# Batch three's load-backs put ahead of the big output copy in one queue, and expert five's rows turned and evicted two blocks sooner

## The diff under test

Before, SyncE issues the two load-backs and, later, the two stores of batch three, and ScalarE issues the 768 KB copy. After, SyncE issues the two load-backs and behind them the copy, and ScalarE issues the two stores. In unit 10's up stage, expert five's rows are turned after block 2 instead of block 4, and VectorE evicts them after the first hidden pair is split, instead of after the third.

```diff
@@ SyncE
             for t in range(TB):
                 i = NT - TB + t
                 sp.dma_start(x_sb[:, i, :], acc_rows[i * P:(i + 1) * P, :]).then_inc(base_in[t], 16)
-            for t in range(TB):
-                i = NT - TB + t
-                sp.wait_ge(acc_free, KD * (LAST - 1) + t + 1)
-                sp.dma_start(out_d[i], x_sb[:, i, :]).then_inc(stored, 16)
+            rest = S * (B - 1)
+            sp.dma_start(out_rows[0:rest, :], acc_rows[0:rest, :]).then_inc(stored, 16)
             sp.wait_ge(stored, 16 * (TB + 1))
@@ ScalarE
             gelus(last)
-            act.wait_ge(added[E - 1], 16 * CH)
-            rest = S * (B - 1)
-            act.dma_start(out_rows[0:rest, :], acc_rows[0:rest, :]).then_inc(stored, 16)
+            for t in range(TB):
+                i = NT - TB + t
+                act.wait_ge(acc_free, KD * (LAST - 1) + t + 1)
+                act.dma_start(out_d[i], x_sb[:, i, :]).then_inc(stored, 16)
@@ TensorE
                 up(u + 2, between={} if is_shared(u) else
-                   {4: lambda: expert_rows(u), 6: slot_weights} if u == NQ0 else {4: lambda: expert_rows(u)})
+                   {4: lambda: expert_rows(u), 6: slot_weights} if u == NQ0 else
+                   {2 if u == LAST - 2 else 4: lambda: expert_rows(u)})
@@ VectorE
                     split_hidden(u + 2, p)
-                    if p == 2 and u > NQ0:
+                    if p == (0 if u == LAST - 2 else 2) and u > NQ0:
                         expert_rows(u)
```

## The program it belongs to

```
x = x + tanh(g_xattn) * xattn(layernorm(x), ctx_2048)
xt = layernorm(x).reshape(T, D)                  # T = 1024, D = 256, H = 1024, R = 32
p, i = top_k(softmax(xt @ gate_w), 2)
for each expert e, for at most cap = 160 rows of each choice:
    h = gelu(buf[e] @ w1[e] + b1[e])
    y = h @ w2[e] + b2[e] + gelu(buf[e] @ wd[e]) @ wu[e]
out = sum over the two choices of p * y[its row]
sh = gelu(xt @ sw1 + sb1) @ sw2 + sb2 + gelu(xt @ swd) @ swu
return x + tanh(g_ffn) * (out + 0.2 * sh)
```

## Where the time went without the edit

| what | before |
|---|---|
| time, median of 3 | 238.19 us (238.1 to 239.25) |
| time of the profiled execution | 238.26 us |
| its span | 236.5 us |
| PE busy | 220.2 us (93%) |
| DVE busy | 183.3 us (78%) |
| ACT busy | 146.2 us (62%) |
| POOL busy | 99.2 us (42%) |
| indirect additions to acc_rows, 24 | 44.9 us, mean 1870 ns |
| copy out<-acc_rows, 768 KB, issue to landing | 4.8 us |
| load-backs x_sb<-acc_rows, 2 of 128 KB, issue to landing (median) | 3.5 us |
| stores out<-x_sb, 2 of 128 KB, issue to landing (median) | 2.4 us |

### Its profile

One profiled execution on the slowest core, in us unless ns is written; L12 is line 12 of the kernel. 1 busy time (PEld: TensorE's weight loads), 2 busy tenths in 40 slices (PEclk: granted clock), 3 DMA queues, 4 the chain that ended last, 5 costly groups with the idle time before them and its releaser, 6 DMA issues.

```text
span 236.5 us, 4477 instructions
## 1 busy us (share of the span) xinstructions
PE 220.2 (93%) x1674; PEld 210.9 (89%) x1674; DVE 183.3 (78%) x385; ACT 146.2 (62%) x297; POOL 99.2 (42%) x94
## 2 busy tenths in 40 slices
PE   5786998999998999999998999999999999999991
PEld 3465887999998999999988999999999999999991
DVE  2989989998958698869949996894985977965431
ACT  3599969843585594585457575765865855803730
POOL 3240502300068997041001878585540630728520
PEclk9999999999999999999999999999999999999999
DMA  6798101148434405911903938739449248284362
GB/s 217 259 218 227 49 3 44 44 162 261 160 98 106 177 0 144 353 40 35 343 12 75 325 70 241 227 44 306 137 43 345 30 59 329 25 211 47 33 155 100
DMA packets 26124, 34.02 MB, mean 144 GB/s; under 512 B 4492, under 2 KB 22854, under 8 KB 26056
## 3 DMA queue, kind: packets, MB, share of 16 engines
q1 hardware_dynamic: 21016, 26.67, 35.4%
q0 software_dynamic: 3968, 5.25, 13.3%
q10 hardware_dynamic: 1120, 1.84, 2.3%
HBM read 28.77 MB, written 6.55 MB: 149 GB/s over the span
## 4 chain that ended last, share of the span: by engine, by line
PE 43%; DVE 23%; DMA 17%; POOL 5%; ACT 5%; issue 5%; SPq 1%; POOLq 1%; DVEq 0%; ACTq 0%
PE ps L743 13%; PE ps L745 12%; PE ps L744 12%; DMA w_raw<-in_L_ffn_w_dram 8%; POOL acc_rows L718 5%; DVE w_lo L1218 4%; DMA acc_rows<-y_sb,tok_idx 4%; DMA gates<-in_g_ffn_dram 3%; DMA x_sb<-acc_rows 2%; PE ps L955 1%; PE ps L940 1%; DVE power L1137 1%; DVE x_sb L1273 1%; DVE xgt_lo L1282 1%; DVE cq_t L1344 1%
## 5 line engine op out<-in xcount | busy, mean ns | idle before, releaser
L462 ACT ACTIVATE gl<-ps,bias_t 128x320 f32<-128x320 f32 (+1 forms) x96 | 48.5, 510 | 47.3 <-PE ps L745 47.0
L718 POOL DMA_INDIRECT acc_rows<-y_sb,tok_idx x24 | 44.9, 1870 | 61.5 <-DVE y_sb L1296 47.7
L1254 DVE TENSOR_TENSOR h_lo<-gl,h_hi 128x640 fp32r<-128x640 f32 (+1 forms) x48 | 37.2, 779 | 6.9 <-ACT h_hi L447 5.7
L705 POOL DMA_INDIRECT xg<-x_rows,tok_idx x24 | 27.6, 1148 | 33.9 <-DVE tok_idx L1354 19.4
L743 PE MATMUL ps<-xgt_hi,w_hi 128*128 128x320 f32 x128 | 40.4, 316 | 1.3 <-DVE xgt_lo L1282 1.3
L745 PE MATMUL ps<-xgt_hi,w_lo 128*128 128x320 f32 x128 | 39.6, 309 | 0.0
L744 PE MATMUL ps<-xgt_lo,w_hi 128*128 128x320 f32 x128 | 39.6, 309 | 0.0
L1252 DVE CAST h_hi<-gl 128x640 fp32r<-128x640 f32 x32 | 16.3, 509 | 17.5 <-ACT gl L462 17.3
L1218 DVE TENSOR_TENSOR w_lo<-w_raw,w_hi 128x1024 fp32r<-128x1024 f32 x20 | 23.6, 1217 | 5.1 <-ACT w_hi L407 5.1
L743 PEld LDWEIGHTS ps<-xgt_hi,w_hi 128*128 128x128 f32 x128 | 24.1, 188 | 1.8 <-DVE xgt_lo L1282 1.8
L407 ACT ACTIVATE w_hi<-w_raw 128x1024 fp32r<-128x1024 f32 x20 | 20.2, 1052 | 6.7 <-DMA w_raw<-in_L_ffn_w_dram 6.4
(11 more groups left out here) (204 smaller groups left out, 614.3 us busy)
## 6 DMA issues: line engine op xcount, KB each, us to landing
w_raw<-in_L_ffn_w_dram SPq DMA_DIRECT2D x16, 1024.0 KB, 7.0
w_raw<-in_L_ffn_sw_dram SPq DMA_DIRECT2D x4, 1024.0 KB, 7.3
x_sb<-in_x_dram SPq DMA_DIRECT2D x4, 256.0 KB, 4.9
ctx_sb<-in_ctx_dram ACTq DMA_DIRECT2D x4, 256.0 KB, 5.4
x_rows<-x SPq DMA_DIRECT2D x4, 256.0 KB, 2.1
acc_rows<-x_sb SPq DMA_DIRECT2D x4, 256.0 KB, 4.5
wu_raw<-in_L_ffn_wu_dram SPq DMA_DIRECT2D x3, 256.0 KB
out_dram<-acc_rows ACTq DMA_DIRECT2D x1, 768.0 KB, 4.8
```

The costliest lines, as they stand in the source:

```text
L462: act.activation(gl[par][:, f, 0:n], src[:, 0:n], ACT.Gelu, bias=bias_t[:, c:c + 1]).then_inc(gelu_done, 1)
L705: pool.indirect_dma_start(out=xg[0:n, (e % 2) * CH + c, :], out_offset=None, in_=x2_rows[:, :], in_offset=bass.IndirectOffsetOnAxis(ap=tok ...
L718: pool.indirect_dma_start(out=acc_rows[:, :], out_offset=bass.IndirectOffsetOnAxis(ap=tok_idx[0:n, col:col + 1], axis=0), in_=y_sb[0:n, e ...
L1254: dve.tensor_tensor(lo, src, hi.bitcast(f32), ALU.subtract).then_inc(h_split, 1)
```

## On the chip

The edit saved 0.91% of the run time.

| what | before | after |
|---|---|---|
| time, median of 20 runs each | 238.28 us (236.88 to 239.98) | 236.43 us (235.15 to 237.46) |
| ratio after to before | | 0.9909, 95% interval 0.989 to 0.9929 |
| time of the profiled execution | 238.26 us | 236.22 us |
| its span | 236.5 us | 234.4 us |
| POOL busy | 99.2 us | 97.3 us |

The account below looks back on a forecast made before the run. The load-backs bound the kernel before, TensorE's end after: 231.54 plus 0.05 wait, 0.48 VectorE and 2.13 store give a span of 234.2 us, 2.3 less; 238.19 - 2.3 = 235.9 us, range 235.3 to 237.1.

Parts of the forecast that it names:

- the load-backs, not TensorE, set the end before: At the kernel's end, VectorE's last instruction idles 2.88 us for the load-back and begins at 233.89 us.
- TensorE's end plus eviction and store: Kernel's end after the change: 231.54, plus 0.05 wait, 0.48 VectorE and 2.13 store give 234.2 us, 2.3 off the span.
- 4 us pass down the chain of experts five, six and seven: GpSimd's additions: expert five's rows evicted 4 us sooner, so load-backs start near 224.5 us instead of 228.39.
- the new queues alone, without the earlier chain: Load-backs alone in their queue from 228.39 us could land near 231.9, costing only some 0.4 us of the gain.
- the 3.5 reckoned with: Load-backs of batch three: 3.5 us, the median of their landings, taken as their time alone in their queue.
- the sum's last term: Store behind the last eviction: 2.13 us, ending the span at 234.2 us.
- the copy holding up the second store: Kernel's end: copy starting at 231.9 us delays the second store by about half of 2.4 us; 239.6 us, slower 0.03.
- taking the load-backs out of the race with the copy: SyncE's queue at the end: load-backs go ahead of the 768 KB copy, one of two attacks on the wait.

## Review

### Why the prediction was right, and where a step of it failed

The main cause: expert five's rows reach the addition chain four microseconds sooner, so the two load-backs of batch three go out at 223.38 us instead of 228.39 and land before TensorE's last product, which sets the end instead. The last eviction began at 233.89 us before, released by a load-back, and begins at 231.79 us after, released by TensorE; the span fell by the same 2.1 us, from 236.5 to 234.4. With the two lines on expert five's rows alone, in the old queues, the kernel took 236.8 us (ratio 0.9935, interval 0.9902 to 0.9969), against 236.43 us (ratio 0.9909, 0.989 to 0.9929) for the whole change; with the new queues alone (the load-backs and behind them the copy from SyncE, the two stores from ScalarE, expert five's rows as before) it took 238.08 us (ratio 1.0003, 0.9975 to 1.0031).

- **That the load-backs, not TensorE, set the end before: right.** With 12 idle products put between the last two down products of the kernel before, TensorE ended 1.41 us later and the time stayed (ratio 1.0016, 0.9978 to 1.0053). In the kernel after, the same products moved the last eviction by 1.35 us and the span by 1.4, and the gain was gone (ratio 0.9989, 0.9953 to 1.0026).
- **That the forecast is TensorE's end plus eviction and store, 2.3 us off the span: right, 2.1 in the profiled pair.** The tail behind the last eviction is 2.13 us in both kernels. The missing 0.2 us is the 0.21 us by which TensorE ended later, of which 0.18 was there ahead of the change. The median fell by 1.85 us and the ratio of 0.9909 stands for 2.2 us of 238.28. The sum of the forecast says nothing of the copy; that the 2.13 us held rests on the copy's landing at about 229.6 us, ahead of the last store's issue at 232.3.
- **That 4 us pass down the chain of experts five, six and seven, with load-backs at 224.5 us: too small.** The eviction came 3.96 us sooner, as reckoned, but the load-backs 5.01 us. The term that was mis-sized is expert five's landing: before, its third addition was issued at 206.75 us, 0.57 us behind a 1 MB weight load, and landed 5.75 us later, at 212.50; after, it went out at 201.79, 4.06 us ahead of that load, and landed 3.7 us later, some 7 us sooner than before. So expert six waited for its own eviction alone and began 4.72 us sooner; between the first additions of experts six and seven another 0.26 us was won. That the load beside it made the landing long is likely from these times, but was not tried apart. The extra microsecond shortened nothing, because the load-backs landed by about 226.0 us (223.8 plus at most 2.2), some 5.5 us ahead of TensorE's last product.
- **That the new queues alone, without the earlier chain, would cost only 0.4 us of the gain: wrong.** They did bring the last eviction to 231.77 us, and the load-backs landed in 2.1 us instead of the 3.5 reckoned with, but the time did not move. The step that failed is the sum's last term, 2.13 us of store, which was carried over to a tail with a copy in it: it measured 3.95 us. With the load-backs released as late as before, the copy went out at 229.39 us and landed at about 234.2; the two stores were issued at 231.18 and 232.3 us and landed 3.9 and 3.6 us later instead of 1.7. In the kernel before, the copy had landed at about 233.2 us and the last store was issued only at 234.4. With the new queues and the copy left out both stores landed in 1.7 us and the time was 235.7 us (ratio 0.9888, 0.9843 to 0.9932). The prediction had named the copy holding up the second store as the way to a slower kernel; that mechanism is real, and it is the earlier chain that keeps it away in the whole change: there the copy is issued at 224.24 us, lands 5.4 us later, at about 229.6, and only the first store, issued at 229.31, meets its end.
- **That taking the load-backs out of the race with the copy is a second gain: not seen beside the first.** The race was real: the second load-back took 5.01 us beside the copy in the kernel before, and with the new queues alone both landed in 2.1. With expert five's rows alone, in the old queues, ScalarE issued the copy behind its last activations, 3.21 us after the load-backs, which landed in 2.1 us, and the tail behind the last eviction was 2.14 us. So the earlier rows end that race as well. Whether the queues add up to 0.3% on top lies within the two intervals and stays open. Which of the two lines of expert five's rows carries more, the turning or the eviction, was not tried.

The Trainium skill, "DMA: Bandwidth & Descriptors", section "Issuing engines are not separate DMA queues", says that transfers started by ScalarE, SyncE or GpSimd run on the same 16 DMA engines and interleave. The runs agree in that the queues are not apart: stores in ScalarE's queue landed in 3.6 and 3.9 us with the copy in SyncE's queue, and in 1.7 with the copy left out. The Trainium skill, "DMA: Bandwidth & Descriptors", section "Latency and other measured facts", gives an HBM access 0.2 us on average and 2 us under high load. The first store lost 2.2 us behind an issue of ordinary length (0.37 us), which is of that size; but the last store, which set the end, lost 1.8 of its 1.9 us in its issue, which lasted 2.18 us instead of 0.36. No run here tells a slow memory from engines shared with the copy.

### What to carry to other kernels

A load moved ahead of a large copy in one queue moves the copy, too: look at what the copy meets next, here the last stores, before the gain is booked. Where a serial chain of landings releases the tail, an eviction a few blocks sooner at its head is worth as much as the slack of the next limit, and no more (here the load-backs went out 5.01 us sooner and the span lost 2.1): count that limit first. Two halves of a change that each look sufficient have to be run apart.

### What the runs showed of the hardware that was not expected

- A store of 128 KB issued while a 768 KB copy between DRAM tensors was still under way landed 3.6 to 3.9 us after issue, against 1.7 alone. ScalarE's issue of the second store itself stretched, from 0.36 to 2.18 us, and ended at about 234.5 us, 0.3 us behind the copy's landing; from the end of its issue the store took 1.4 us, much as without the copy (1.3). Why the first store's issue, 1.1 us earlier beside the same copy, kept its 0.37 us, the runs do not show:

```profile
L622 ACTq DMA_DIRECT2D out_dram<-x_sb x2: 366/1272/2177, 231.2 to 232.3; - x2
...
DMA to landing us min/median/max: 3.6/3.9/4.8
```

These are two lines of the view of the output tensor in the kernel with the new queues and expert five's rows as before; the first gives minimum, median and maximum of the issue in ns, the second those of all three landings on the output, the copy's 4.8 among them.
- GpSimd's second addition of expert five took 2.56 us before and 1.56 us after (203.89 and 199.93 us), the same rows to the same tensor. In expert six the long addition was the third before (2.47 us, at 216.68) and the first after (2.52 us, at 208.04). The runs do not show why.
